# Attention's output projection as three fp32r matmuls on high and low parts, with the outputs split tile by tile

**Trace summary.** One profiled execution on the slowest core, in us unless ns is written; L12 is line 12 of the kernel. 1 busy time (PEld: TensorE's weight loads), 2 busy tenths in 40 slices (PEclk: granted clock), 3 DMA queues, 4 the chain that ended last, 5 costly groups with the idle time before them and its releaser, 6 DMA issues.

```text
span 589.1 us, 8759 instructions
## 1 busy us (share of the span) xinstructions
PE 528.8 (90%) x2860; PEld 381.9 (65%) x2860; DVE 496.9 (84%) x1019; ACT 223.1 (38%) x343; POOL 105.3 (18%) x95
## 2 busy tenths in 40 slices
PE   6689999996869999897989899897969988999996
PEld 5378999984645454454545454454538877999995
DVE  5768989989585999999999999999693558889997
ACT  2344444442253344342444344342410145444442
POOL 4644335401110000000000000000052003344320
PEclk9699999999997999999999999999979998999999
DMA  8901111000000000000000000000021001111002
GB/s 267 368 18 37 54 36 36 0 2 1 2 0 2 0 0 2 1 0 0 0 0 0 0 0 0 0 0 2 0 99 45 1 1 37 37 53 36 18 0 73
DMA packets 9098, 18.05 MB, mean 31 GB/s; under 512 B 1264, under 2 KB 3312, under 8 KB 8944
## 3 DMA queue, kind: packets, MB, share of 16 engines
q1 hardware_dynamic: 8784, 17.70, 9.2%
q10 hardware_dynamic: 288, 0.02, 0.0%
HBM read 16.67 MB, written 1.05 MB: 30 GB/s over the span
## 4 chain that ended last, share of the span: by engine, by line
PE 39%; DVE 23%; issue 7%; ACT 2%; DVEq 1%; ACTq 0%
PE ps L220 9%; PE ps L221 8%; PE ps L222 8%; PE ps L626 5%; DVE psum_acc L1028 4%; DVE pr L1003 4%; PE ps L528 4%; DVE qu L990 2%; PE ps L505 2%; DVE q_lo L995 2%; DVE qu L976 2%; PE ps L536 2%; DVE qt__86 L983 1%; DVE zT L1033 1%; DVE qt__86 L982 1%
## 5 line engine op out<-in xcount | busy, mean ns | idle before, releaser
L737 ACT ACTIVATE pr<-ps 128x1024 f32<-128x1024 f32 (+1 forms) x96 | 77.6, 810 | 146.4 <-PE ps L222 146.4
L895 DVE SCALAR_TENSOR_TENSOR x<-ps,g_now,x 128x256 f32<-128x256 f32 x256 | 105.9, 475 | 18.5 <-PE ps L222 18.3
L303 POOL TENSOR_TENSOR w_hi<-w_raw,ones 128x512 fp32r<-128x512 f32 x36 | 39.3, 1092 | 402.2 <-DMA w_raw<-in_ffn 267.5
L528 PE MATMUL ps<-pr,vv 128*64 128x512 f32 (+3 forms) x384 | 84.4, 519 | 23.5 <-DVE pr L1007 22.8
L220 PE MATMUL ps<-w_hi,m_hi 128*128 128x256 f32 x288 | 81.8, 284 | 5.8 <-DVE m_lo L901 5.8
L222 PE MATMUL ps<-w_hi,m_lo 128*128 128x256 f32 x288 | 82.0, 285 | 0.0
L221 PE MATMUL ps<-w_lo,m_hi 128*128 128x256 f32 x288 | 82.0, 285 | 0.0
L220 PE MATMUL ps<-q_hi,kk_hi 128*128 128x512 f32 (+1 forms) x192 | 73.3, 382 | 2.9 <-DVE qt__86 L983 1.2
L220 PEld LDWEIGHTS ps<-q_hi,kk_hi 128*128 128x128 f32 x192 | 36.5, 190 | 49.6 <-issue 32.4
L672 ACT CAST m_hi<-mm 128x512 fp32r<-128x512 f32 x72 | 44.8, 622 | 59.6 <-PE ps L222 59.4
L221 PE MATMUL ps<-q_lo,kk_hi 128*128 128x512 f32 (+1 forms) x192 | 66.9, 349 | 0.0
(11 more groups left out here) (117 smaller groups left out, 774.3 us busy)
## 6 DMA issues: line engine op xcount, KB each, us to landing
w_raw<-in_ffn SPq DMA_DIRECT2D x36, 256.0 KB, 2.7
wo<-in_wo SPq DMA_DIRECT2D x1, 2048.0 KB, 13.0
x<-in_x SPq DMA_DIRECT2D x8, 128.0 KB, 2.8
out<-x SPq DMA_DIRECT2D x8, 128.0 KB, 1.9
uq<-in_uq SPq DMA_DIRECT2D x1, 512.0 KB, 6.0
uk<-in_uk SPq DMA_DIRECT2D x1, 512.0 KB, 6.9
qr<-in_qr SPq DMA_DIRECT2D x1, 512.0 KB, 7.7
qs<-in_qs SPq DMA_DIRECT2D x1, 512.0 KB, 8.1
```

The source lines that it names most:

```text
L303: nc.gpsimd.tensor_tensor(w_hi[:, slot, :], w_raw[:, slot, :], ones[:, 0:1].to_broadcast([P, EW]), ALU.mult).then_inc(w_cut[f], 1)
L528: ins = nc.tensor.matmul(ps[2][h * DL:(h + 1) * DL, qt, q0:q0 + w], vv[:, kb, :], pr[:, s % NPB, h, 0:w], start=(kb == 0), stop=last, skip ...
L737: nc.scalar.activation(pr[:, s % NPB, :, 0:w], ps[s % 2][:, :, 0:w], ACT.Exp, scale=SCALE).then_inc(exp_done, 1)
L895: nc.vector.scalar_tensor_tensor(out=x[:, t, :], in0=unit_out(m, b), scalar=0.5 if j is None else g_now[:, t, j:j + 1], in1=x[:, t, :], op ...
```

**Timings so far.**

| what | us |
|---|---|
| median of 3 runs | 588.62 (586.52 to 590.53) |
| profiled execution, its own time | 590.91 |
| its span in the profile | 589.1 |
| TensorE busy (PE) | 528.8 (90%) |
| VectorE busy (DVE) | 496.9 (84%) |
| ScalarE busy (ACT) | 223.1 (38%) |
| GpSimd busy (POOL) | 105.3 (18%) |
| mean granted TensorE clock | 0.971 |
| ScalarE cast of 128x512, f32 to fp32r (L672), mean of one | 0.622 |
| normalisation in `oT`, 128x512 (L1048): shortest / median / longest | 0.683 / 0.685 / 1.522 |

**Reference program.**

```python
weights = jax.nn.softmax(scores / jnp.sqrt(jnp.float32(d_qk)), axis=-1)
attn = jnp.einsum('bhqk,bhkd->bhqd', weights, v)          # 16 heads
out = attn.transpose(0, 2, 1, 3).reshape(B, S, H * D_H) @ W_O.T
...
x = x + 0.5 * _L0_ffn_ref(_layernorm(x, axis=-1), ...)
x = x + _L0_attn_ref(_layernorm(x, axis=-1), ...)
x = x + 0.5 * _L0_ffn_ref(_layernorm(x, axis=-1), ...)
```

**Change tried.** The output projection of each tile becomes 24 fp32r matmuls, three for each pair of heads: high by high, high by low and low by high. The high and low parts of `bb` are made once, during the first pair of heads, by ScalarE (copy to fp32r) and GpSimd (subtraction). Those of the outputs are made tile by tile: ScalarE copies 128x1024 elements of `oT` to `o_hi`, VectorE subtracts to get `o_lo`. They lie in a ring of three buffers in the room of `qw`, so the split of tile t waits for the projection of tile t - 3.

```diff
@@ -51,6 +51,7 @@
 LEAD = 9
 WARM = 16
 NPB = 6
+ORING = 3
 SCALE = 1.0 / float(np.sqrt(np.float32(DH + DR)))
 CLIP = 80.0
 CLIP_LO, CLIP_HI = float(np.exp(-CLIP * SCALE)), float(np.exp(CLIP * SCALE))
@@ -160,9 +161,14 @@
         vv = sb("vv", [P, NT, DL])
         cq = sb("cq", [P, S], F32R)
 
-        qw = sb("qw", [P, NP, 2, 3, P], F32R)
+        qw, o_hi, o_lo = shared(
+            "head_queries_or_outputs",
+            [("qw", [P, NP, 2, 3, P], F32R)],
+            [("o_hi", [P, ORING, NP, P], F32R), ("o_lo", [P, ORING, NP, P], F32R)])
         qw_now = sb("qw_now", [P, 2, 2, 3, P], F32R)
         bb = sb("bb", [P, NP, D])
+        bb_hi = sb("bb_hi", [P, NP, D], F32R)
+        bb_lo = sb("bb_lo", [P, NP, D], F32R)
         rzT = sb("rzT", [P, HALF // BT])
 
 
@@ -211,6 +217,7 @@
         o_taken, o_done = sem("o_taken"), sem("o_done")
         z_done, zT_ready, rzT_ready, rzb_ready = sem("z_done"), sem("zT_ready"), sem("rzT_ready"), sem("rzb_ready")
         proj_o, x_attn = sem("proj_o"), sem("x_attn")
+        bb_high, bb_low, o_high, o_low = sem("bb_high"), sem("bb_low"), sem("o_high"), sem("o_low")
 
         block = ctx.enter_context(nc.Block())
 
@@ -354,6 +361,11 @@
                 nc.gpsimd.tensor_tensor(kk_lo[:, w], kk[:, w], kk_hi[:, w].bitcast(F32), ALU.subtract
                                         ).then_inc(klo_ready, 1)
 
+            for k in range(2):
+                h = slice(k * NP // 2, (k + 1) * NP // 2)
+                pool.wait_ge(bb_high, k + 1)
+                nc.gpsimd.tensor_tensor(bb_lo[:, h, :], bb[:, h, :], bb_hi[:, h, :].bitcast(F32), ALU.subtract
+                                        ).then_inc(bb_low, 1)
             experts(1)
             experts_loop(1)
 
@@ -619,17 +631,18 @@
 
                 def out_projection(t):
 
-                    pe.wait_ge(o_done, 2 * NP - (1 if t < HT else 0))
+                    pe.wait_ge(o_low, t + 1)
                     if t >= 4:
                         pe.wait_ge(x_attn, t - 3)
                     for p in range(NP):
-                        ins = nc.tensor.matmul(ps[t % 4 // 2][:, t % 2, 0:D], oT[:, p, t * P:(t + 1) * P], bb[:, p, :],
-                                               start=(p == 0), stop=(p == NP - 1))
+                        ins = three(ps[t % 4 // 2][:, t % 2, 0:D], (o_hi[:, t % ORING, p, :], o_lo[:, t % ORING, p, :]),
+                                    (bb_hi[:, p, :], bb_lo[:, p, :]), p == 0, p == NP - 1)
                     ins.then_inc(proj_o, 1)
 
                 pe.wait_ge(add_done, NA * NP)
                 pe.wait_ge(zT_ready, 2 * NP - 1)
                 sums(1)
+                pe.wait_ge(bb_low, 2)
                 out_projection(0)
                 for t in range(1, HT + 2):
                     out_projection(t)
@@ -782,9 +795,18 @@
                         stage(p + 1, 1 - par)
                     if more and 4 <= s <= 7:
                         high(4 * p + 4 + s - 4, s - 4, 1 - par)
+                    if first and s in (7, 8):
+                        h = slice((s - 7) * NP // 2, (s - 6) * NP // 2)
+                        sc.wait_ge(b_used, s - 6)
+                        nc.scalar.copy(bb_hi[:, h, :], bb[:, h, :]).then_inc(bb_high, 1)
 
                 pairs(sc, slot)
                 take(NP - 1, 1)
+                for t in range(NT):
+                    sc.wait_ge(o_done, 2 * NP - (1 if t < HT else 0))
+                    if t >= ORING:
+                        sc.wait_ge(proj_o, t - ORING + 1)
+                    nc.scalar.copy(o_hi[:, t % ORING, :, :], oT[:, :, t * P:(t + 1) * P]).then_inc(o_high, 1)
                 norm_hi(2, 0)
 
             norm_hi(0, 0)
@@ -1105,15 +1127,26 @@
                 add(NP - 1, NS - 2)
                 add(NP - 1, NS - 1)
                 normalise(NP - 1, 2 * NP - 2, 0)
+
+                def output_low(t):
+                    ve.wait_ge(o_high, t + 1)
+                    nc.vector.tensor_tensor(o_lo[:, t % ORING, :, :], oT[:, :, t * P:(t + 1) * P],
+                                            o_hi[:, t % ORING, :, :].bitcast(F32), ALU.subtract).then_inc(o_low, 1)
+
                 turn(2 * NP - 1)
+                output_low(0)
                 invert(2 * NP - 1)
                 turn_back(2 * NP - 1)
                 normalise(NP - 1, 2 * NP - 1, 1)
+                output_low(1)
+                output_low(2)
 
                 def residual_attention(t):
                     ve.wait_ge(proj_o, t + 1)
                     nc.vector.tensor_tensor(x[:, t, :], ps[t % 4 // 2][:, t % 2, 0:D], x[:, t, :], ALU.add
                                             ).then_inc(x_attn, 1)
+                    if t + ORING < NT:
+                        output_low(t + ORING)
                     ve.wait_ge(x_attn, t + 1)
 
                 statistics(2, range(HT), residual_attention)
```

**After the run.** The edit cost 0.76% of the run time.

The kernel became slower by 0.76%: 593.75 us median (589.97 to 595.33, 20 runs) against 588.54 us (584.94 to 591.43, 20 runs), a ratio of 1.0076 with a 95% interval of 1.0055 to 1.0096. The ratio is that of the means; the medians are 5.2 us apart. The forecast was 589.0 us, in 585.5 to 592.5. Ratios are formed from undisturbed executions, which leaves out one in this document, of 595.04 us, among those of the last experiment.

A forecast was written before the change was run, and what follows sets the result against it. The prediction took TensorE to bound the kernel where the change acts, in the output projection from 439 to 469 us. Its terms: 588.6 - 4.6 + 3.0 + 0.8 + 1.2 = 589.0 us, range 585.5 to 592.5.

The forecast's parts named there:

- the price of GpSimd's work beside a busy VectorE: Early in attention, some 5 us of GpSimd weight subtractions slow VectorE by 0.5 to 2 us, some of it hidden.
- up to twice: End of attention: VectorE's subtraction takes 1.18 us with GpSimd idle, up to twice that beside GpSimd cutting expert weights.
- the forecast's sum: Whole kernel: 588.6 - 4.6 + 3.0 + 0.8 + 1.2 = 589.0 us.
- The prices in the projection: Output projection: 24 fp32r matmuls take 2.88 us per tile instead of 3.45, saving 4.6 us in all.
- The later start: First projection tile: copy, transpose and subtraction come first, so TensorE starts 2.5 to 3.5 us later.
- The slower first tile: First projection tile: its slow start costs perhaps 0.5 to 1 us more after the longer idle.
- twice the 0.62 us cast: Before the first projection tile: ScalarE's 128x1024 copy takes some 1.1 us.
- the tail: End of attention: matmul saving against later start and slow first tile, netting -1 to +1 us.
- The way named in the prediction for a slower end: Projection: subtractions of about 2.4 us put VectorE behind, losing 1 us in each of six tiles: 595 us; slower 0.06.

The follow-up runs named there:

- the last experiment: The whole change with one of two GpSimd weight subtractions replaced by a ScalarE copy, against the kernel before: 590.03 us, ratio 1.0022 (0.9980 to 1.0065).

**Why the prediction missed: GpSimd's weight split held VectorE.**

**Main cause.** The change is slower because the low parts of the projection's weights are made by two GpSimd subtractions during the first pair of heads, where VectorE is the limit, and VectorE stood still for most of that time. The loss lies in one stretch, from ScalarE's first copy into `oT` to its third. Two of VectorE's instructions there took 2.86 and 2.69 us instead of 0.68 and 0.55, which is 4.3 us lost in 5.5 us of GpSimd work; 0.8 us more came as a wait for an exponential, after TensorE had idled 4.23 us and run at a granted clock of 0.50. Together the stretch grew by 5.1 us, from 32.47 to 37.58. The weights' split alone, on the old kernel, gave the same stretch (37.64 us) and a time ratio to the kernel before of 1.0059 (1.0027 to 1.0091); with the change in place but without GpSimd's two instructions the stretch was 32.45 us and the ratio 1.0014 (0.9978 to 1.0050).

**The step that failed** was the price of GpSimd's work beside a busy VectorE. The prediction saw the GpSimd work ("some 5 us") and that VectorE was busy 217 of 230 us there, but put the price at 0.5 to 2 us, "some of it hidden", as if GpSimd only slowed VectorE. The traces show a full stop: with one of the two subtractions left, GpSimd's instruction ended at 201.69 + 2.75 = 204.44 us, and VectorE's, begun at 202.13 us, ended at 205.00 us, 0.56 us later, about its own length of 0.68 us. So each of these GpSimd instructions cost VectorE what was left of it, and with VectorE as the limit nothing was hidden: one lengthened the stretch by 2.2 us, two by 5.1. The trace of the kernel before had the sign already, which the prediction read as a slowing of "up to twice" and used for the end of attention alone: GpSimd's piece of 1.22 us begun at 436.95 us ended at 438.17, and VectorE's normalisation, begun at 437.20, ended at 438.72 us, 0.55 us later, where it takes 0.68 us by itself. With 5.1 in place of 1.2 us the forecast's sum would have been 592.9 us, against 593.75 measured.

The Trainium skill, page "SBUF — State Buffer", section "Who interferes with whom", says that VectorE and GpSimd share a port pair under an exclusive lock: whichever issues first has it for its whole instruction, and the other is blocked. The same section of the Trainium skill says that VectorE contends when it reads two inputs from SBUF while GpSimd reads SBUF, or when it works in a 2-port mode. The trace agrees, in that a subtraction with two inputs (2.86 us) and a `tensor_scalar` (2.69 us) were held; which mode the latter ran in, no run here shows.

**The prices in the projection came close.** Three fp32r matmuls for one fp32: forecast 2.88 us per tile instead of 3.45, measured 2.88 us from the second tile to the fifth. The later start, forecast at 2.5 to 3.5 us, was 2.84 us. The slower first tile, forecast to cost 0.5 to 1 us, cost 0.65: it took as long as before (451.99 - 446.43 = 5.56 us against 444.71 - 439.23 = 5.48 us) where 0.57 us less had been counted. The granted clock was 0.50 to 0.51 through nearly all of it, from 446 to 452 us; in the kernel before it was 0.50 to 442 us and 0.88 from there to 445. The seven tiles after it and the transposes among them took 3.4 us less (473.21 - 451.99 = 21.22 against 469.37 - 444.71 = 24.66 us), where seven times 0.57 would be 4.0; that is 0.6 us which the sum did not have. One product was off, to no effect: twice the 0.62 us cast is 1.24 us and not 1.1, and the copy took 1.05 us.

That leaves a gain of 0.5 to 0.7 us in the tail, from the end of attention to the next router, in these two traces, in the forecast -1 to +1. So small a gain can't be told from the difference of two executions of one projection (1.0 us), and its size stays open.

**The rivals.** That ScalarE's copies of the weights do the harm is out: with four of them and no GpSimd work the loss was gone. That the split of the outputs costs more than the matmuls save is out by the same run, which kept it. That VectorE waits for the weights' split whoever makes it is out by the trace with both subtractions on VectorE: they took 2.35 us, with no wait before them, and the stretch grew by 2.25 us instead of 5.1 (the time, at a ratio of 1.0047, 1.0008 to 1.0086, would not decide it). The way named in the prediction for a slower end, that VectorE falls behind TensorE on most tiles of the projection, did not happen: from the second tile to the fifth they came every 2.88 us, and TensorE waited for no `o_lo` after the first.

**What stays open.** The last 0.8 us of the 5.1 was read, not isolated: the wait for the exponential, 0.79 and 0.78 us, stands in the two traces with both GpSimd subtractions and in neither of those with one or none. Open too is the stage behind the next router: it took 110.3 to 110.4 us in the three executions with GpSimd subtractions of the weights, at a granted clock of 1.00 in its first 20 us, and 111.9 to 113.6 us in the three without, at 0.85 to 0.92. Whether GpSimd's work has part in that or three executions of each kind fell so by chance, no run tells; the growth of the first stretch does not depend on it.

**What to carry to other kernels.**

Work that is moved to GpSimd in a stage that VectorE bounds is to be priced as VectorE time, at nearly GpSimd's whole length, where VectorE runs instructions of the kinds that were held here: VectorE's own 2 x 1.2 us lengthened the stretch by 2.25 us and GpSimd's 2 x 2.75 us by 5.1, and two more ScalarE copies in their place by nothing (32.45 against 32.47 us). The weights' low parts, done at 206.8 us and needed at 446.4, could be made where VectorE has slack; no run here tried that. And three fp32r matmuls for one fp32 are a small gain to begin with (2.88 for 3.45 us per tile, 4.6 us over eight tiles), most of which the first split on the critical path (2.84 us) already eats.

**What the runs showed of the hardware.**

A VectorE instruction that GpSimd holds up is recorded as one long busy instruction, not as idle time: VectorE counts 6.57 us busy from 201.0 to 207.6 us, while two of its instructions there were held 4.3 us. It is found by comparing the length of one shape (0.68 and 2.86 us), not by looking for idle time. How much is lost goes by what is left of GpSimd's instruction: the first split of the outputs, begun 0.84 us before the end of a 1.03 us piece of GpSimd's cutting of expert weights, took 1.93 us for a 128x1024 subtraction, and 1.22 us alone.

The hold goes the other way as well. The sixth and the eighth of GpSimd's pieces, each of which met such a subtraction of the outputs, took 2.13 and 2.14 us; in the run with the weights' split alone, where the outputs are not split, the same two took 1.27 us each.

Not every VectorE instruction is held: a transpose of 128x512 elements begun at 438.71 us, inside a GpSimd piece that ran from 438.01 to 439.68 us, took its usual 0.70 us.
